# Folding the first sample's adapter before the plan is known, with the table, x and the first weights let in behind its first pieces

## The chip, the cores and the metric

The kernel runs on one core of a Trainium2 chip. The metric is the device time of one execution in microseconds (us). Engines: TensorE (PE, with its weight loads PEld), VectorE (DVE), ScalarE (ACT), GpSimd (POOL) and SyncE (SP, which only issues transfers here).

## What is computed

Two adapter layers with residuals on 64 samples of 64 channels by 1024 columns, all in float32:

```
x = x + L0_ffn(L0_cond(x))
x = x + L1_ffn(L1_cond(x))

L0_cond: y = einsum('bct,bcd->bdt', x, weights[condition])     # 64 x 64 mix of the channels, per sample, 16 tables
L0_ffn:  y @ W_base.T + b_base + top-2 routed low-rank experts (8 experts of rank 16) of y
L1_cond: w = weight[adapter_ids]; z = einsum('bsi,boi->bso', x, w)   # a 1024 x 1024 matrix per sample, 8 of them
L1_ffn:  16 * softmax-scored low-rank experts (8 of rank 16) of z, router with bias br
```

The ids of L1_cond lie between 3 and 7, so at most five of its eight matrices ("adapters") are used; here all five are.

## The kernel before

**Folding.** L1's matrix is only ever used through the 128 rows of A and the 8 rows of the router. So the kernel first multiplies each used adapter by these 136 columns (`ag1`) and keeps the result (`folded`). One adapter comes in 8 pieces (units) of 512 KB; a unit is 8 float32 matmuls of 136 columns, which the trace records as 16 passes (L391). Units go through a ring of eight buffers (`stage`), one semaphore each (`unit_landed`). TensorE counts finished units in `unit_done`, ScalarE copies each from one of two PSUM banks to `folded` (L511) and counts in `unit_copied`; TensorE may begin a unit when the one two before it has been copied.

**The plan.** Which adapters are folded, and how many, is data. VectorE works it out in 11 small steps from the adapter ids (L543 to L559, counted by `plan_step`): `plan[0:8]` lists the used adapters in rising order, `plan[8]` their number. `adapters_in_use` (L203) waits for the plan and loads the number into a register; SP, TensorE and ScalarE each run a loop of that length, and load the adapter's number in it (`adapter_at`).

**The start, queue by queue.** SP issues the adapter ids, `ag1`, the first rows of x (L229), then waits for the plan and issues the units (L240), each when its buffer's last unit is done. ScalarE issues both halves of the condition table (L412), `br_rows` (L413) and the condition ids (L414); it then waits for all four (`small_landed`, 64), loads two condition numbers (L417) and copies their 64 x 64 weights to `wc` (L426). TensorE starts with `make_yT(0, 0)` (L286: 8 matmuls, recorded as 16 passes), the first mix of the main path, and then folds. ScalarE and VectorE make the high and low part of the mixed y (L434, L567). GpSimd loads L0's weights w0 in 10 pieces of 464 KB and two more pieces of 512 KB (L741, `load_side`) through two buffers; VectorE splits each into high and low part (L713, L715; `side_lo` counts). Behind these GpSimd loads the bias rows (L749).

**The main path.** After the fold, TensorE runs 32 tiles of two samples each (`iteration`): three products per weight tile (L273 to L275), the mix of the next tile, transposes (L320) and the folded adapter (L332). The order on each engine is written out by hand; every wait is a semaphore count.

The change touches the SP block, the TensorE block before its loop over the tiles (`make_yT`, the fold at L386 to L395), the ScalarE issues at L411 to L414 and its fold loop at L501 to L514, the plan steps on VectorE, VectorE's loop over the side pieces (L709 to L716) and GpSimd's first issues (L743).

Of the kernel before, what the change touches and what calls it, by code (L numbers as in the profile page):

```python
# [50 lines left out]
def build(nc, x, cond_ids, adapter_ids, w_cond, w0, bias, b0, w1, ag1, b1, br, out):  # L51
    with ExitStack() as ctx:  # L52
        def sb(name, shape, dt):
            return ctx.enter_context(nc.sbuf_tensor(name, shape, dt))
# [55 lines left out]
        used_before = scratch[:, 712:720]  # L110
        used_no = scratch[:, 720:728]
        plan_f = scratch[:, 728:737]
        plan = sb("plan", [1, EXPERTS + 1], I32)


# [72 lines left out]
        lwT_lo_done = sem("lwT_lo_done")  # L188
        out_done = sem("out_done")
        final_done = sem("final_done")  # L190
        PLAN_STEPS = 11
        ROUTE_STEPS = 11
        SCORE_STEPS = 7

# [8 lines left out]
        def adapters_in_use(eng):  # L203

            eng.wait_ge(plan_step, PLAN_STEPS)
            return eng.value_load(plan[0:1, EXPERTS:EXPERTS + 1], min_val=1, max_val=EXPERTS)

        def adapter_at(eng, n):
            return eng.value_load(plan[0:1, bass.ds(n, 1)], min_val=0, max_val=EXPERTS - 1)
# [15 lines left out]
        @block.sync  # L225
        def _(sp):
            def load_x(q, r):
                s = r % RING
                sp.dma_start(ring[:, s, :], x[bass.ds(4 * q + r, 1), :, :].rearrange("a p n -> (a p) n")  # L229
                             ).then_inc(x_landed[s], 16)  # L230

            sp.dma_start(ids[:, SAMPLES:], adapter_ids).then_inc(ids_landed, 16)
            sp.dma_start(ag1_raw[:, :, :].rearrange("p k n -> p (k n)"), ag1).then_inc(ag1_landed, 16)
            load_x(0, 0)
            in_use = adapters_in_use(sp)
            with sp.Fori(0, in_use) as n:
                e = adapter_at(sp, n)
                for c in range(KC):
                    sp.wait_ge(unit_done, KC * n + c + 1)
                    sp.dma_start(stage[:, c, :], w1[bass.ds(KC * e + c, 1), :, :].rearrange("a p n -> (a p) n")  # L240
                                 ).then_inc(unit_landed[c], 16)

            def store_out(q, r):
                s = r % RING
                sp.wait_ge(final_done, 8 * q + 2 * r + 2)
                sp.dma_start(out[bass.ds(4 * q + r, 1), :, :].rearrange("a p n -> (a p) n"), ring[:, s, :]
                             ).then_inc(stored[s], 16)

            for r in range(1, RING):
                load_x(0, r)  # L250

            def iteration(q, r, last=False):

                store_out(q, r - 2)
                if not last:

                    sp.wait_ge(stored[(r - 2) % RING], 16 * q + 16 * ((r - 2) // RING + 1))
                    load_x(q, r + 2)

            with sp.Fori(0, (TILES - 4) // 4) as q:  # L260
                for r in range(2, 6):
                    iteration(q, r)
            for r in range(TILES - 2, TILES + 2):
                iteration(0, r, last=True)
            for s in range(RING):
                sp.wait_ge(stored[s], 16 * TILES // RING)
# [3 lines left out]
        def _(pe):  # L270
# [6 lines left out]
            def make_yT(q, r, batch):  # L277
                later = not isinstance(q, int)
                if batch == 0:
                    pe.wait_ge(x_landed[r % RING], 16 * q + 16 * (r // RING + 1))  # L280
                    pe.wait_ge(wc_done, 8 * q + 2 * r + 2)
                    if r >= 3 or later:

                        pe.wait_ge(lg_done, 8 * q + 2 * (r - 3) + 2)
                for c in range(batch * KC // 2, (batch + 1) * KC // 2):
                    mm = pe.matmul(turn_ps[batch][:, (c % 4) * P:(c % 4 + 1) * P],  # L286
                                   ring[:, r % RING, c * P:(c + 1) * P], wc[:, :],
                                   start=True, stop=True, skip_group_check=True)
                mm.then_inc(yT_done, 1)
# [47 lines left out]
            def iteration(q, r, l0=True, l1=True, l1_out=True, ahead=True):  # L337
# [37 lines left out]
                    pe.transpose(low_ps[:, 0:P], lw[:, :], identity[:, :]).then_inc(lwT_done, 1)  # L375
                if l0:
                    pe.wait_ge(hwT_lo_done, 4 * q + r + 1)
                    for g in range(3):
                        delta(g).then_inc(main_done, 1)

            pe.wait_ge(const_set, 6)
            make_yT(0, 0, 0)
            make_yT(0, 0, 1)
            in_use = adapters_in_use(pe)
            pe.wait_ge(ag1_landed, 16)
            with pe.Fori(0, in_use) as n:  # L386
# [7 lines left out]
            pe.wait_ge(unit_copied, KC * in_use + BANKS)  # L394
            pe.wait_ge(side_lo, len(sides))  # L395
# [12 lines left out]
        @block.scalar  # L408
        def _(act):

            for half in range(2):  # L411
                act.dma_start(cond_table[half * CH:(half + 1) * CH, :, :], w_cond).then_inc(small_landed, 16)  # L412
            act.dma_start(br_rows[:, :], br.partition_broadcast(P)).then_inc(small_landed, 16)  # L413
            act.dma_start(ids[:, 0:SAMPLES], cond_ids).then_inc(small_landed, 16)  # L414
# [62 lines left out]
            def iteration(q, r, l0=True, l1=True, ahead=True, ahead2=True, loaded=None):  # L477
# [20 lines left out]
                if l0:  # L498
                    adapter_high(q, r, adapters)

            act.wait_ge(small_landed, 64)  # L501
            act.wait_ge(const_set, 6)
            cond(0, 0, cond_nos(0, 0))
            yT_high(0, 0)
            cond(0, 1, cond_nos(0, 1))
            in_use = adapters_in_use(act)
            with act.Fori(0, in_use) as n:
                e = adapter_at(act, n)
                for c in range(KC):
                    act.wait_ge(unit_done, KC * n + c + 1 + STAGE)  # L510
                    act.copy(folded[:, bass.ds(e, 1), c, :].rearrange("p a n -> p (a n)"),  # L511
                             main_ps[c % BANKS][:, 0:HG]).then_inc(unit_copied, 1)
            loaded = cond_nos(0, 2), adapter_nos(0, 0)
            act.wait_ge(unit_copied, KC * in_use + BANKS)  # L514
# [11 lines left out]
        def _(dve):  # L526
# [7 lines left out]
            def plan_after(instruction, step):  # L534
# [13 lines left out]
            plan_after(dve.tensor_tensor(lower[:, :, :], e_cols, e_rows, ALU.is_lt), 4)  # L548
            plan_after(dve.tensor_tensor(lower[:, :, :], lower[:, :, :],
                                         used[:, :].unsqueeze(1).to_broadcast(over_e), ALU.mult), 5)  # L550
            plan_after(dve.reduce_sum(used_before[:, :], lower[:, :, :], AX.X), 6)
            plan_after(dve.tensor_tensor(used_no[:, :], used[:, :], expert_no[0:1, :], ALU.mult), 7)
            plan_after(dve.tensor_tensor(pairs[:, :, :], used_before[:, :].unsqueeze(1).to_broadcast(over_e),
                                         e_rows, ALU.is_equal), 8)
            plan_after(dve.tensor_tensor(pairs[:, :, :], pairs[:, :, :],
                                         used_no[:, :].unsqueeze(1).to_broadcast(over_e), ALU.mult), 9)
            dve.reduce_sum(plan_f[:, 0:EXPERTS], pairs[:, :, :], AX.X)
            plan_after(dve.reduce_sum(plan_f[:, EXPERTS:], used[:, :], AX.X), 10)
            plan_after(dve.tensor_copy(plan[:, :], plan_f[:, :]), 11)  # L559

            def yT_low(q, r):
                if r >= 2 or not isinstance(q, int):
# [143 lines left out]
                        dve.wait_ge(main_done, 12 * q + 3 * r + g + 1)  # L706
                        add_base(q, r, g)

            yT_low(0, 0)  # L709
            for n, (width, _, hi, lo) in enumerate(sides):  # L710
                raw = side_raw[n % 2][:, 0:width]
                dve.wait_ge(side_landed[n % 2], 16 * (n // 2 + 1))
                dve.tensor_copy(hi, raw).then_inc(side_hi, 1)  # L713
                dve.wait_ge(side_hi, n + 1)
                dve.tensor_tensor(lo, raw, hi, ALU.subtract).then_inc(side_lo, 1)  # L715
# [15 lines left out]
        def _(pool):  # L731
# [7 lines left out]
            def load_side(n):  # L739
                width, src, _, _ = sides[n]  # L740
                pool.dma_start(side_raw[n % 2][:, 0:width], src).then_inc(side_landed[n % 2], 16)  # L741

            load_side(0)  # L743
            load_side(1)
            for n in range(2, len(sides)):
# [81 lines left out]
```

## Time and profile before

| | us |
|---|---|
| median of 3 runs | 766.86 (766.81 to 767.2) |
| profiled execution, its own time | 765.97 |
| its span, first to last instruction | 763.8 |
| TensorE busy in the span | 737.2 (97%) |
| VectorE, GpSimd, ScalarE busy | 396.9, 251.0, 202.9 |

The span lies 2.2 us under the time of its own execution, and that execution 0.9 us under the median. A line such as `14.00 3.50 PE L286 ... x16` of the timeline gives start, length, engine, line and operation, and how many instructions were merged; what stands in brackets is the idle time before it and what ended it. SPq, ACTq and POOLq are the engines' queues, where transfers are issued and registers loaded.

### The profile page before, as it was taken

To read this page: it belongs to the slowest core of one execution; us is meant where nothing else is said; L and a number is where in the kernel's file an instruction comes from. 1 tells how busy PE (TensorE), PEld (TensorE's weight loads), DVE (VectorE), ACT (ScalarE), POOL (GpSimd) and SP (SyncE) were. 2 spreads that over 40 slices of the span, in tenths; PEclk is the share of its full clock that TensorE was granted. 3 is DMA by queue.
4 is the path that set the end of the run, shared out by engine and by line. 5 is a ranking of instruction groups with operands and counts; after the bars stand their busy time and mean duration, and the time that the engine had idled before them with its cause. 6 is when DMAs were issued, how large, how long until landed. Compare 5 with 4: busy or idle time off the path is not lost.

```text
span 763.8 us, 14260 instructions
## 1 busy us (share of the span) xinstructions
PE 737.2 (97%) x4768; PEld 719.1 (94%) x4768; DVE 396.9 (52%) x1198; ACT 202.9 (27%) x490; POOL 251.0 (33%) x150
## 2 busy tenths in 40 slices
PE   2999999999999999999999999999999999999993
PEld 2999999999999999999999999999999999999992
DVE  2442035665556555555556665555555555566653
ACT  1111123332222232222323322222322223233220
POOL 1111043333333333333333333333333333333332
PEclk9999999999999999999999999999999999999995
DMA  9999400101111111111101111111111111011001
GB/s 330 358 397 361 151 1 30 55 32 53 56 55 55 55 55 55 55 55 55 55 31 51 35 47 55 55 55 55 55 55 55 55 55 55 34 49 44 13 28 55
DMA packets 16677, 62.16 MB, mean 81 GB/s; under 512 B 2068, under 2 KB 2068, under 8 KB 16660
## 3 DMA queue, kind: packets, MB, share of 16 engines
q1 hardware_dynamic: 15122, 55.09, 19.5%
q0 software_dynamic: 1232, 6.33, 2.3%
q10 hardware_dynamic: 306, 0.53, 0.3%
q8 instruction: 9, 0.15, 0.1%
q14 instruction: 8, 0.07, 0.0%
HBM read 45.16 MB, written 16.78 MB: 81 GB/s over the span
## 4 chain that ended last, share of the span: by engine, by line
PE 96%; DMA 1%; POOLq 1%; ACT 0%; DVE 0%; ACTq 0%; issue 0%; POOL 0%; DVEq 0%
PE main_ps L273 20%; PE main_ps L274 20%; PE main_ps L275 20%; PE main_ps L391 10%; PE turn_ps L286 8%; PE low_ps L332 4%; PE turn_ps L332 4%; PE turn_ps L320 4%; PE out_ps L273 2%; PE out_ps L274 2%; PE out_ps L275 2%; DMA ids<-in_cond_ids 1%; POOLq L52 1%; PE low_ps L375 1%; PE out_ps L369 0%
## 5 line engine op out<-in xcount | busy, mean ns | idle before, releaser
L273 PE MATMUL main_ps<-w_lo,yT 128*128 128x386 f32 (+1 forms) x768 | 271.3, 353 | 0.0
L274 PE MATMUL main_ps<-w_hi,yT 128*128 128x386 f32 (+1 forms) x768 | 260.4, 339 | 0.0
L275 PE MATMUL main_ps<-w_hi,yT 128*128 128x386 f32 (+1 forms) x768 | 260.2, 339 | 0.0
L768 POOL TENSOR_TENSOR adapter<-folded,adapter 128x1088 fp32r<-128x1088 f32 x64 | 160.5, 2529 | 18.6 <-issue 18.6
L273 PEld LDWEIGHTS main_ps<-w_lo,yT 128*128 128x128 f32 x768 | 145.2, 189 | 0.1
L274 PEld LDWEIGHTS main_ps<-w_hi,yT 128*128 128x128 f32 x768 | 145.2, 189 | 0.0
L275 PEld LDWEIGHTS main_ps<-w_hi,yT 128*128 128x128 f32 x768 | 144.5, 188 | 0.0
L764 POOL TENSOR_TENSOR wait_col<-zero_cols 128x1 f32<-128x1 f32 x32 | 6.2, 193 | 367.9 <-ACT adapter L444 367.9
L585 DVE COPY hg<-main_ps 128x136 f32<-128x136 f32 x32 | 9.6, 299 | 168.7 <-PE main_ps L275 168.7
L757 POOL TENSOR_TENSOR ring<-ring,bias_rows 128x1024 f32<-128x1024 f32 x32 | 76.3, 2384 | 52.3 <-PE turn_ps L286 46.0
L434 ACT CAST yT<-turn_ps 128x512 fp32r<-128x512 f32 x64 | 37.5, 586 | 190.8 <-PE turn_ps L286 188.6
L286 PEld LDWEIGHTS turn_ps<-wc,ring 128*128 128x128 f32 x512 | 67.8, 195 | 17.2 <-issue 14.0
L286 PE MATMUL turn_ps<-wc,ring 128*128 128x128 f32 x512 | 68.9, 279 | 14.4 <-ACT wc L426 14.0
L391 PE MATMUL main_ps<-ag_raw,stage 128*128 128x136 f32 x640 | 74.3, 279 | 0.0
L391 PEld LDWEIGHTS main_ps<-ag_raw,stage 128*128 128x128 f32 x640 | 74.2, 190 | 0.0
L444 ACT CAST adapter<-folded 128x1088 fp32r x64 | 67.5, 1105 | 0.1
L573 DVE TENSOR_TENSOR x1T<-turn_ps,x1T 128x512 fp32r<-128x512 f32 x64 | 41.2, 685 | 46.7 <-ACT x1T L453 46.7
L567 DVE TENSOR_TENSOR yT<-turn_ps,yT 128x512 fp32r<-128x512 f32 x64 | 43.9, 686 | 30.4 <-ACT yT L434 30.4
L453 ACT CAST x1T<-turn_ps 128x512 fp32r<-128x512 f32 x64 | 34.5, 591 | 54.7 <-PE turn_ps L320 54.7
L679 DVE TENSOR_TENSOR ring<-ring,main_ps 128x250 f32<-128x250 f32 (+2 forms) x96 | 46.7, 507 | 4.1 <-PE main_ps L275 4.1
L581 DVE TENSOR_TENSOR ring<-ring,out_ps 128x512 f32<-128x512 f32 x64 | 44.0, 687 | 7.1 <-PE out_ps L275 2.3
L332 PE MATMUL low_ps<-adapter,x1T 128*128 128x272 f32 x256 | 38.2, 292 | 4.4 <-POOL adapter L768 4.4
(93 smaller groups left out, 775.3 us busy)
## 6 DMA issues: line engine op xcount, KB each, us to landing
stage<-in_w SPq DMA_DIRECT2D x40, 512.0 KB, 6.4
ring<-in_x SPq DMA_DIRECT2D x32, 512.0 KB, 3.3
out<-ring SPq DMA_DIRECT2D x32, 512.0 KB, 2.6
y<-in_w POOLq DMA_DIRECT2D x5, 464.0 KB, 6.3
bias_rows<-in_w POOLq DMA_DIRECT2D x5, 464.0 KB, 6.5
ag_raw<-in_ag SPq DMA_DIRECT2D x1, 544.0 KB, 5.0
cond_table<-in_w_cond ACTq DMA_DIRECT2D x2, 256.0 KB
y<-in_b POOLq DMA_DIRECT2D x1, 512.0 KB, 6.7
```

The costliest lines, as they stand in the source:

```text
L273: pe.matmul(dst, st_hi, mv_lo, start=start, stop=False, skip_group_check=True)
L274: pe.matmul(dst, st_lo, mv_hi, start=False, stop=False, skip_group_check=True)
L275: return pe.matmul(dst, st_hi, mv_hi, start=False, stop=stop, skip_group_check=True)
L286: mm = pe.matmul(turn_ps[batch][:, (c % 4) * P:(c % 4 + 1) * P], ring[:, r % RING, c * P:(c + 1) * P], wc[:, :], start=True, stop=True, sk ...
L332: mm = pe.matmul(bank[:, 0:2 * HG], x1T[:, k, b, :, :].rearrange("p h n -> p (h n)"), adapter[:, k, b, :, :].rearrange("p h n -> p (h n)") ...
L391: mm = pe.matmul(main_ps[c % BANKS][:, 0:HG], stage[:, c, oc * P:(oc + 1) * P], ag1_raw[:, oc, :], start=(oc == 0), stop=(oc == KC - 1))
L444: act.copy(adapter[:, :, b, 0, :], folded[:, bass.ds(e, 1), :, :].rearrange("p a k n -> p (a k) n")).then_inc(adapter_hi_done, 1)
L567: dve.tensor_tensor(yT[r % 2][:, 1, cols], turn_ps[b][:, :], yT[r % 2][:, 0, cols], ALU.subtract).then_inc(yT_lo_done, 1)
L581: dve.tensor_tensor(row, row, out_ps[b][:, :], ALU.add).then_inc(final_done, 1)
L679: dve.tensor_tensor(row, row, main_ps[g][:, a0 - a:b - a], ALU.add).then_inc(x1_done, 1)
L757: pool.tensor_tensor(row, row, bias_rows[:, :], ALU.add).then_inc(xb_done, 1)
L768: pool.tensor_tensor(adapter[:, :, b, 1, :], folded[:, bass.ds(e, 1), :, :].rearrange("p a k n -> p (a k) n"), adapter[:, :, b, 0, :], ALU ...
```

## The change

SP, ScalarE and TensorE no longer wait for the plan before the first adapter. A new `first_adapter` reads the first sample's adapter id straight from the landed ids. SP issues that adapter's 8 units at once, with the first rows of x behind the fourth. TensorE folds it first, then does the first mix, then waits for the plan and loops over the other adapters from 1. The plan marks the first adapter as not to be listed again (two more steps), counts the others plus one (`is_le` in place of `is_lt` shifts the places by one), and takes at least 2 (one more step): 14 steps.

ScalarE now issues the condition ids and `br_rows` first, and the two halves of the table only when unit 0 has landed. It takes units 0 to 3, waits for the table, copies the weights for the first mix, takes units 4 to 7, and makes the high part of y and the second mix's weights. GpSimd's side pieces wait for unit 0 too. VectorE makes the low part of the first y behind the fourth side piece. TensorE's wait for the side pieces ahead of the first tile is split: 10 there, all 12 ahead of `delta` in the first tile.

```
+        def first_adapter(eng):
+            eng.wait_ge(ids_landed, 16)
+            return eng.value_load(ids[0:1, SAMPLES:SAMPLES + 1], min_val=0, max_val=EXPERTS - 1)
 # SP
-            load_x(0, 0)
-            in_use = adapters_in_use(sp)
-            with sp.Fori(0, in_use) as n:
+            e = first_adapter(sp)
+            for c in range(KC):
+                load_unit(e, c)
+                if c == 3:
+                    load_x(0, 0)
+            total = adapters_in_use(sp)
+            with sp.Fori(1, total) as n:
 # TensorE
-            pe.wait_ge(const_set, 6)
-            make_yT(0, 0, 0)
-            make_yT(0, 0, 1)
-            in_use = adapters_in_use(pe)
-            pe.wait_ge(ag1_landed, 16)
-            with pe.Fori(0, in_use) as n:
+            pe.wait_ge(ag1_landed, 16)
+            fold(0)
+            pe.wait_ge(const_set, 6)
+            make_yT(0, 0, 0)
+            make_yT(0, 0, 1)
+            total = adapters_in_use(pe)
+            with pe.Fori(1, total) as n:
+                fold(n)
+            pe.wait_ge(unit_copied, KC * total + BANKS)
+            pe.wait_ge(side_lo, W0_PIECES)
 ...
+                    if first:
+                        pe.wait_ge(side_lo, len(sides))
 # ScalarE
+            act.dma_start(ids[:, 0:SAMPLES], cond_ids).then_inc(small_landed, 16)
+            act.dma_start(br_rows[:, :], br.partition_broadcast(P)).then_inc(small_landed, 16)
+            act.wait_ge(unit_landed[0], 16)
             for half in range(2):
                 act.dma_start(cond_table[half * CH:(half + 1) * CH, :, :], w_cond).then_inc(small_landed, 16)
 ...
+            e = first_adapter(act)
+            total = adapters_in_use(act)
+            for c in range(KC // 2):
+                take_unit(0, e, c)
             act.wait_ge(small_landed, 64)
             act.wait_ge(const_set, 6)
             cond(0, 0, cond_nos(0, 0))
+            for c in range(KC // 2, KC):
+                take_unit(0, e, c)
             yT_high(0, 0)
             cond(0, 1, cond_nos(0, 1))
+            with act.Fori(1, total) as n:
 # VectorE
-            yT_low(0, 0)
             for n, (width, _, hi, lo) in enumerate(sides):
+                if n == 4:
+                    yT_low(0, 0)
 # GpSimd
+            pool.wait_ge(unit_landed[0], 16)
             load_side(0)
             load_side(1)
```

## Rows read from the trace of the kernel before

**Rows 1.** The chain that ended last, shares of the span by engine
```profile
PE 96%; DMA 1%; POOLq 1%; ACT 0%; DVE 0%; ACTq 0%; issue 0%; POOL 0%; DVEq 0%
```

**Rows 2.** That chain in order of time, 0 to 92.5 us: start, length, what
```profile
2.66 7.95 DMA ids<-in_cond_ids
...
10.63 0.49 ACTq L417
...
11.40 0.30 ACTq L417
...
14.00 3.50 PE turn_ps L286 x16
17.51 74.15 PE main_ps L391 x640
```

**Rows 3.** Timeline of the start: start, length, engine, line, operation, count
```profile
1.20 0.37 SPq L233 DMA_DIRECT2D ag_raw<-in_ag  x1
...
2.32 0.32 DVE L543 CAST folded<-ids 1x64 f32<-1x64 int32 x1 [1.15 <-DMA ids<-in_adapter_ids]
...
5.82 0.16 DVE L559 CAST plan<-folded 1x9 int32<-1x9 f32 x1
7.80 50.99 SPq L240 DMA_DIRECT2D stage<-in_w  x30
...
11.96 0.33 SPq L240 DMA_DIRECT2D stage<-in_w  x1
...
12.05 1.28 ACT L426 ACT_TABLE_LOAD   x1 [11.92 <-issue]
...
18.77 0.63 DVE L713 CAST w_hi<-y 128x928 fp32r<-128x928 f32 x1
19.43 1.12 DVE L715 TENSOR_TENSOR w_lo<-y,w_hi 128x928 fp32r<-128x928 f32 x1
...
20.85 0.54 POOL L741 DMA_DIRECT2D y<-in_w  x1 [17.66 <-DVE w_lo L715]
...
21.39 0.33 SPq L240 DMA_DIRECT2D stage<-in_w  x1
```

**Rows 4.** Stretches: from:to, length, busy by engine, PEclk, DMA share, GB/s
```profile
8.00:10.00 2.00, 0.00 (x0) 0.00 (x0) 0.00 (x0) 0.00 (x0) 0.00 (x0) 1.00 1.03 406
...
36.00:40.00 4.00, 4.00 (x37) 4.00 (x36) 2.18 (x3) 0.67 (x3) 0.54 (x1) 1.00 1.02 410
```

**Rows 5.** Transfers issued at 7.80, 11.96, 19.54, 20.85, 21.39: size, us to landing
```profile
stage<-in_w SPq DMA_DIRECT2D x1, 512.0 KB, 4.3
...
stage<-in_w SPq DMA_DIRECT2D x1, 512.0 KB, 9.2
...
stage<-in_w SPq DMA_DIRECT2D x1, 512.0 KB, 3.3
...
y<-in_w POOLq DMA_DIRECT2D x1, 464.0 KB, 4.9
...
stage<-in_w SPq DMA_DIRECT2D x1, 512.0 KB, 5.1
```

**Rows 6.** Timeline around the end of the fold
```profile
64.80 1.23 DVE L715 TENSOR_TENSOR b_lo<-bias_rows,b_hi 128x1024 fp32r<-128x1024 f32 x1
...
77.54 1.29 SPq L229 DMA_DIRECT2D ring<-in_x  x3
...
92.09 1.16 PE L286 MATMUL turn_ps<-wc,ring 128*128 128x128 f32 x8 [0.45 <-ACT folded L511]
```

**Rows 7.** Stretches, TensorE alone: busy, (passes that touch it), PEclk, DMA share, GB/s
```profile
15.00:16.00 1.00, 1.00 (x6) 1.00 1.03 414
...
18.00:19.00 1.00, 1.00 (x11) 1.00 1.00 401
```

**Rows 8.** The tail: timeline of TensorE, and a stretch as in rows 4
```profile
748.69 2.15 PE L332 MATMUL low_ps<-adapter,x1T 128*128 128x272 f32 x8 [4.44 <-POOL adapter L768]
...
748.00:753.00 5.00, 3.97 (x16) 3.68 (x16) 1.47 (x4) 0.00 (x0) 0.59 (x1) 0.50 0.00 0
```

More of the change, by code:

```diff
@@ L112, in build @@
         plan_f = scratch[:, 728:737]
+        not_first = scratch[:, 744:752]
         plan = sb("plan", [1, EXPERTS + 1], I32)
@@ L190, in build @@
         final_done = sem("final_done")
-        PLAN_STEPS = 11
+        PLAN_STEPS = 14
         ROUTE_STEPS = 11
@@ L205, in adapters_in_use @@
             eng.wait_ge(plan_step, PLAN_STEPS)
-            return eng.value_load(plan[0:1, EXPERTS:EXPERTS + 1], min_val=1, max_val=EXPERTS)
+            return eng.value_load(plan[0:1, EXPERTS:EXPERTS + 1], min_val=2, max_val=EXPERTS)
+        def first_adapter(eng):
+            eng.wait_ge(ids_landed, 16)
+            return eng.value_load(ids[0:1, SAMPLES:SAMPLES + 1], min_val=0, max_val=EXPERTS - 1)
         def adapter_at(eng, n):
@@ L230, in load_x, with load_unit @@
                              ).then_inc(x_landed[s], 16)
+            def load_unit(e, c):
+                sp.dma_start(stage[:, c, :], w1[bass.ds(KC * e + c, 1), :, :].rearrange("a p n -> (a p) n")
+                             ).then_inc(unit_landed[c], 16)
             sp.dma_start(ids[:, SAMPLES:], adapter_ids).then_inc(ids_landed, 16)
             sp.dma_start(ag1_raw[:, :, :].rearrange("p k n -> p (k n)"), ag1).then_inc(ag1_landed, 16)
-            load_x(0, 0)
-            in_use = adapters_in_use(sp)
-            with sp.Fori(0, in_use) as n:
+            e = first_adapter(sp)
[5 more added lines that the diff above has]
+            with sp.Fori(1, total) as n:
                 e = adapter_at(sp, n)
@@ L239, in _ @@
                     sp.wait_ge(unit_done, KC * n + c + 1)
-                    sp.dma_start(stage[:, c, :], w1[bass.ds(KC * e + c, 1), :, :].rearrange("a p n -> (a p) n")
-                                 ).then_inc(unit_landed[c], 16)
+                    load_unit(e, c)
             def store_out(q, r):
@@ L377, in iteration, with fold @@
                     pe.wait_ge(hwT_lo_done, 4 * q + r + 1)
+                    if first:
+                        pe.wait_ge(side_lo, len(sides))
                     for g in range(3):
                         delta(g).then_inc(main_done, 1)
-            pe.wait_ge(const_set, 6)
-            make_yT(0, 0, 0)
-            make_yT(0, 0, 1)
-            in_use = adapters_in_use(pe)
-            pe.wait_ge(ag1_landed, 16)
-            with pe.Fori(0, in_use) as n:
+            def fold(n):
                 for c in range(KC):
@@ L393, in _ @@
                     mm.then_inc(unit_done, 1)
-            pe.wait_ge(unit_copied, KC * in_use + BANKS)
-            pe.wait_ge(side_lo, len(sides))
+            pe.wait_ge(ag1_landed, 16)
[8 more added lines that the diff above has]
+            pe.wait_ge(side_lo, W0_PIECES)
             pe.wait_ge(yT_lo_done, 2)
@@ L409, in _ @@
         def _(act):
+            act.dma_start(ids[:, 0:SAMPLES], cond_ids).then_inc(small_landed, 16)
+            act.dma_start(br_rows[:, :], br.partition_broadcast(P)).then_inc(small_landed, 16)
+            act.wait_ge(unit_landed[0], 16)
             for half in range(2):
                 act.dma_start(cond_table[half * CH:(half + 1) * CH, :, :], w_cond).then_inc(small_landed, 16)
-            act.dma_start(br_rows[:, :], br.partition_broadcast(P)).then_inc(small_landed, 16)
-            act.dma_start(ids[:, 0:SAMPLES], cond_ids).then_inc(small_landed, 16)
             def cond_nos(q, r):
@@ L499, in iteration, with take_unit @@
                     adapter_high(q, r, adapters)
+            def take_unit(n, e, c):
+                act.wait_ge(unit_done, KC * n + c + 1 + STAGE)
+                act.copy(folded[:, bass.ds(e, 1), c, :].rearrange("p a n -> p (a n)"),
+                         main_ps[c % BANKS][:, 0:HG]).then_inc(unit_copied, 1)
+            e = first_adapter(act)
+            total = adapters_in_use(act)
+            for c in range(KC // 2):
+                take_unit(0, e, c)
             act.wait_ge(small_landed, 64)
@@ L503, in _ @@
             cond(0, 0, cond_nos(0, 0))
+            for c in range(KC // 2, KC):
+                take_unit(0, e, c)
             yT_high(0, 0)
             cond(0, 1, cond_nos(0, 1))
-            in_use = adapters_in_use(act)
-            with act.Fori(0, in_use) as n:
+            with act.Fori(1, total) as n:
                 e = adapter_at(act, n)
                 for c in range(KC):
-                    act.wait_ge(unit_done, KC * n + c + 1 + STAGE)
-                    act.copy(folded[:, bass.ds(e, 1), c, :].rearrange("p a n -> p (a n)"),
-                             main_ps[c % BANKS][:, 0:HG]).then_inc(unit_copied, 1)
+                    take_unit(n, e, c)
             loaded = cond_nos(0, 2), adapter_nos(0, 0)
-            act.wait_ge(unit_copied, KC * in_use + BANKS)
+            act.wait_ge(unit_copied, KC * total + BANKS)
             iteration(0, 0, l1=False, loaded=loaded)
@@ L547, in _ @@
             plan_after(dve.reduce_max(used[:, :], asks[:, :, :], AX.X), 3)
-            plan_after(dve.tensor_tensor(lower[:, :, :], e_cols, e_rows, ALU.is_lt), 4)
+            plan_after(dve.tensor_scalar(not_first[:, :], expert_no[0:1, :], ids_f[:, 0:1], None,
+                                         ALU.not_equal), 4)
+            plan_after(dve.tensor_tensor(used[:, :], used[:, :], not_first[:, :], ALU.mult), 5)
+            plan_after(dve.tensor_tensor(lower[:, :, :], e_cols, e_rows, ALU.is_le), 6)
             plan_after(dve.tensor_tensor(lower[:, :, :], lower[:, :, :],
-                                         used[:, :].unsqueeze(1).to_broadcast(over_e), ALU.mult), 5)
-            plan_after(dve.reduce_sum(used_before[:, :], lower[:, :, :], AX.X), 6)
-            plan_after(dve.tensor_tensor(used_no[:, :], used[:, :], expert_no[0:1, :], ALU.mult), 7)
+                                         used[:, :].unsqueeze(1).to_broadcast(over_e), ALU.mult), 7)
+            plan_after(dve.reduce_sum(used_before[:, :], lower[:, :, :], AX.X), 8)
+            plan_after(dve.tensor_tensor(used_no[:, :], used[:, :], expert_no[0:1, :], ALU.mult), 9)
             plan_after(dve.tensor_tensor(pairs[:, :, :], used_before[:, :].unsqueeze(1).to_broadcast(over_e),
-                                         e_rows, ALU.is_equal), 8)
+                                         e_rows, ALU.is_equal), 10)
             plan_after(dve.tensor_tensor(pairs[:, :, :], pairs[:, :, :],
-                                         used_no[:, :].unsqueeze(1).to_broadcast(over_e), ALU.mult), 9)
+                                         used_no[:, :].unsqueeze(1).to_broadcast(over_e), ALU.mult), 11)
             dve.reduce_sum(plan_f[:, 0:EXPERTS], pairs[:, :, :], AX.X)
-            plan_after(dve.reduce_sum(plan_f[:, EXPERTS:], used[:, :], AX.X), 10)
-            plan_after(dve.tensor_copy(plan[:, :], plan_f[:, :]), 11)
+            plan_after(dve.reduce_sum(plan_f[:, EXPERTS:], used[:, :], AX.X), 12)
+            plan_after(dve.tensor_scalar(plan_f[:, EXPERTS:], plan_f[:, EXPERTS:], 1.0, 2.0, ALU.add, ALU.max), 13)
+            plan_after(dve.tensor_copy(plan[:, :], plan_f[:, :]), 14)
             def yT_low(q, r):
```

## The prediction

> **What bounds the kernel now.** I began with the chain that ended last, by engine: TensorE holds 96% of it [rows 1], so a microsecond counts only where TensorE's line has a hole or a slow stretch. In order of time that chain [rows 2] has one large hole that the change touches, its start: nothing runs on TensorE until 14.00 us, because the condition ids land only after 7.95 us behind the condition table, two register loads follow, then ScalarE's table load and the mix's weight copy. Then come the first mix (3.50 us) and 74.15 us of folding without a hole: 40 pieces (16 passes each), so 1.85 us a piece, ending at 91.66 us. The reader should next see in the timeline of the start [rows 3] that SP had the adapter ids at 2.32 us, yet issued the first piece of w1 only at 7.80 us: it waited for the plan (5.82 + 0.16 = 5.98 us) and did two register loads. Last I read the transfers: from 8 us on they run at 406 to 410 GB/s in the stretches shown [rows 4], which I take for the ceiling. Eight pieces queued with nothing beside them landed from 7.80 + 4.3 = 12.1 to 11.96 + 9.2 = 21.2 us, so one per 1.29 us [rows 3, 5].
>
> **The new start.** After the change TensorE's first work is piece 0 of the first sample's adapter. It needs ag1, issued at 1.20 us as before, and the piece. SP sees the ids at 2.32 us [rows 3]; one register load takes 11.40 - 10.63 = 0.77 us [rows 2] and the address and issue some 0.2 us, so the piece is issued at 3.3 us. Upper bound for that step: the old 7.80 - 5.98 = 1.82 us with two loads and the loop's entry, which gives 4.1. A lone piece lands in 3.3 us; the first piece of before, with others in flight, took 4.3 [rows 5]. Only ag1 is ahead now, and by the lone price it lands at 4.6 and leaves room, so I take 3.3: TensorE starts at **6.6 us** (6.4 to 8.4, by 3.06 + 3.3 and 4.1 + 4.3) in place of 14.00, a gain of **7.4 us**.
>
> **What stays on TensorE's line.** The same 640 passes, 74.15 us. The mix moves behind piece 7 and still takes its time, but full speed there is 1.16 us for 8 passes [rows 6] where the first 16 took 3.50. That is no gain: the half-speed stretch lies at the beginning of activity (6 passes touch the microsecond from 15, 11 that from 18 [rows 7]), so it now falls on piece 0, which takes about 3.4 us in place of 1.85. Old excess 3.50 - 2 x 1.16 = 1.2, new excess 1.55; I cost the swap at 0 (bounds -0.4 to +0.4).
>
> **The new wait: pieces 1 to 7.** Before, eight pieces were landing while TensorE did something else. Now it eats one per 1.85 us from 6.6 us on, and the piece 0 signal releases at the same instant both halves of the table (ACT) and two pieces of w0 (POOL). Without any stall TensorE wants piece 4 at 6.6 + 3.4 + 3 x 1.85 = 15.55 and piece 7 at 21.1. In SP's queue five loads (pieces 1 to 3, x, piece 4) at 1.29 follow piece 0: 13.05; piece 7 at 16.9. To this comes what the others take: the table, 0.5 MB, 1.29; each w0 piece 464/512 x 1.29 = 1.17 (bounds 0, if SP's older queue goes first, and 1.8, as the piece issued at 21.39 behind a w0 load of 20.85 took 5.1 in place of 3.3 [rows 5]). Two w0 pieces are ahead of piece 4: 13.05 + 1.29 + 2.34 = 16.7, 1.1 late. Two more get in before piece 7, since the first ones land about 5 us after their issue near 7 [rows 5] and DVE frees their buffers 0.63 + 1.12 us later [rows 3]: 16.9 + 1.29 + 4 x 1.17 = 22.9, 1.8 late. The largest lateness is the stall: **1.8 us** (0 to 16.9 + 1.29 + 7.2 - 21.1 = 4.3). I take the middle price, as the ceiling of [rows 4] allows no better when all queues hold work. After piece 7 the mix gives the transfers some 2 us without a piece eaten, and steady need (512 KB per 1.85 us and 464 KB per about 4.1) is just under 410 GB/s, so I add nothing, at most 1 us.
>
> **Edits that I cost at nothing, and their cover.**
> - *Three more plan steps on DVE* (some 0.2 us each, plan at 6.7 us): SP asks for the plan only after eight issues (about 8 us), TensorE after piece 7. If that cover were gone they would cost 0.7.
> - *ACT's order.* It now copies pieces 0 to 3, then waits for the table, copies weights for the mix, then pieces 4 to 7. TensorE may run to piece 5 before it needs the copy of piece 4; it wants piece 6 at 19.25. From landing to weights before: 10.63 to 14.00, 3.4 us with a table load of which 1.28 is now spent earlier, at piece 0's copy; with the copy itself some 2.4. So a table landed by 16.8 is free; I expect 13 to 15. The table load at piece 0 (done near 10.0, copy at 11.6) must end before piece 2 at 11.85: 0.2 us of cover.
> - *First low half of y (DVE) behind four w0 pieces.* DVE may wait there until the mix is made (about 27 us). Behind it are the later w0 pieces and, through POOL, their loads and the bias; the last low half ended at 64.80 + 1.23 us, 25 us ahead of need [rows 6], and DVE now starts on its first piece some 6 us earlier than 18.77.
> - *Wait for 10 instead of 12 side pieces, and the load of x behind piece 3*: same cover; x rows 1 to 3 are issued behind the last pieces as before (77.54 against the mix at 92.09 [rows 6]).
> - *adapters_in_use of at least 2*: here the plan holds five adapters (640 passes of 16 per piece, 8 pieces each), so no adapter is folded twice.
>
> **Sum.** In the profiled execution 765.97 - 7.4 + 1.8 = 760.4. It lies 0.9 under the median 766.86; from the median: 766.86 - 5.6 = **761.2 us**. Everything behind the fold moves along unchanged.
>
> **Rivals.**
> 1. *The pieces keep ahead* (stall under 0.7): SP's seven pieces are issued 3 to 8 us and mostly queued before the others are let in; if the transfers go by age, piece 7 at 16.9 is early. Against it speaks the 5.1 for 3.3 of [rows 5]. 766.86 - 7.4 = 759.5. The Trainium skill, "DMA: Bandwidth & Descriptors", "Queues, rings and completion order", says that each transfer engine takes turns between the queues that hold work; by that rule this rival gives way to the forecast, and the 5.1 agrees.
> 2. *Heavier contention*: each w0 piece costs 1.8 and the start slips by up to 1 us: 766.86 - 7.4 + 4.3 = 763.8, up to 765.3.
> 3. *The wait moves to ACT*: the table is now issued at about 6.7 us instead of first of all, and competes with eight pieces; with its four pieces copied, ACT stands before it and TensorE stops at piece 6. Free up to a landing at 16.8; at 24.2 the whole gain is gone: 766.9. Before, ids behind the table landed 7.95 us after issue [rows 2], which would be 15; so little speaks for it.
> 4. *Slower*: TensorE's clock. The granted clock was 0.50 after TensorE had waited 4.44 us [rows 8]. If short waits for pieces keep it at the lower of its levels (1.2 GHz) through the first adapter, each of pieces 1 to 7 takes 3.7 instead of 1.85 and the mix 3.5 instead of 1.9: + 14.6, no stall then: 766.86 - 7.4 + 14.6 = 774. It decides from four pieces on (4 x 1.85 = 7.4). Against it: the first rise came after some 3 us of unbroken passes, and pieces 0 to 3 can run unbroken here. The Trainium skill, "TensorE: Matmul & The Clock Gate", "HAM oscillation", describes just this: matmul bursts separated by waits for DMA that start slow every time; no gap that I expect here is near the 4.44 of the trace.
>
> **How the numbers follow.** Forecast 761.2 (760.4 to 762.9): 0.48. Rival 1 (759.2 to 760.4): 0.20. Rival 2 (762.9 to 765.3): 0.18. Rival 3: 0.07. Rival 4: 0.07. The range 759.2 to 764.8 holds the first two and most of rival 2, some 0.82. A measurement of this kernel can tell about 0.2%, 1.5 us, from no change; the first three lie beyond that, so faster 0.86, same 0.07, slower 0.07.
>
> **What would show it.** TensorE's first pass near 6.6 us on piece 0; the first unit copy on ACT near 10 behind its table load; idle time of TensorE before some of pieces 4 to 7 that ends with a piece's landing and sums to 1.8; the mix without a wait at about 25 us; a last fold pass near 86. Wrong if the first pass comes after 8.4, if TensorE waits on ACT's copy at piece 6, or if the microseconds gained come back as a slow clock or as waits for pieces of the second adapter.

## The result, and the profile after

| | before | after |
|---|---|---|
| median, us | 767.03 (6 runs, 766.65 to 767.89) | 763.92 (6 runs, 763.57 to 764.91) |
| profiled execution, us | 765.97 | 764.91 |
| its span, us | 763.8 | 763.1 |

The ratio is 0.9963, interval [0.9953, 0.9974]: 3.1 us faster by the medians, where 5.6 was forecast. The profiled execution of after is the longest of its six, so its trace shows less gain than the median: the mix that follows the fold starts at 90.54 in place of 92.09 us [rows 6], 1.55 us earlier, and 0.65 of it is left in the span. From that mix to the last instruction the trace of before takes 671.7 us and that of after 672.6; all fourteen traces of this document lie between 671.7 and 672.9 there. What is behind the fold is thus unchanged to about 1 us, and what makes this spread stays open.

Shares of the chain that ended last, after; the line that answers to [rows 1]:

```profile
PE 95%; DMA 2%; POOLq 1%; DVE 0%; SPq 0%; ACT 0%; issue 0%; POOL 0%; ACTq 0%; DVEq 0%
```

A transfer now holds 2% of it, 15 us. The chain in order of time, after, 0 to 95 us (start, length, what), answers to [rows 2]:

```profile
2.19 0.46 SPq L211
...
6.26 15.02 DMA stage<-in_w
...
21.32 7.68 PE main_ps L400 x64
29.00 1.78 PE turn_ps L298 x16
30.78 59.32 PE main_ps L400 x512
...
90.54 1.16 PE turn_ps L298 x8
```

This is the main reading: TensorE's new start is not on the chain at all. The chain runs from SP's register load through its issues to one transfer, issued at 6.26 and landed 15.02 us later, and only from there on TensorE. That transfer is piece 4 of the first adapter. From piece 4 to the second mix nothing is lost: 64 passes in 7.68 us (1.92 a piece), the mix 1.78, 512 passes in 59.32 (1.85 a piece).

The timeline of the start, after (answers to [rows 3]):

```profile
2.27 0.18 DVE L572 CAST folded<-ids 1x64 f32<-1x64 int32 x1 [1.10 <-DMA ids<-in_adapter_ids]
...
3.15 1.99 SPq L238 DMA_DIRECT2D stage<-in_w  x4
...
9.26 10.15 PE L400 MATMUL main_ps<-ag_raw,stage 128*128 128x136 f32 x64 [9.26 <-DMA stage<-in_w]
...
13.35 1.28 ACT L523 ACT_TABLE_LOAD   x1 [13.22 <-PE main_ps L400]
...
18.59 0.64 DVE L751 CAST w_hi<-y 128x928 fp32r<-128x928 f32 x1 [12.17 <-DMA y<-in_w]
...
21.32 7.68 PE L400 MATMUL main_ps<-ag_raw,stage 128*128 128x136 f32 x64 [1.90 <-DMA stage<-in_w]
```

TensorE folds pieces 0 to 3 from 9.26 us, then stands 1.90 us for piece 4. Transfers issued at 3.15 (piece 0), 4.75 (piece 3) and 6.26 (piece 4), after, with us to landing, answer to [rows 5]:

```profile
stage<-in_w SPq DMA_DIRECT2D x1, 512.0 KB, 6.0
...
stage<-in_w SPq DMA_DIRECT2D x1, 512.0 KB, 8.3
...
stage<-in_w SPq DMA_DIRECT2D x1, 512.0 KB, 15.0
```

Landings: 9.2, 13.0, 21.3. Pieces 0 to 3 come 1.28 apart, as before; between pieces 3 and 4, with x, the table and two w0 pieces among them, lie 8.24 us. Stretches of after (columns as in [rows 4]; the last two are DMA share and GB/s):

```profile
10.00:12.00 2.00, 2.00 (x11) 2.00 (x10) 0.00 (x0) 0.00 (x0) 0.71 (x2) 1.00 1.03 422
...
16.00:18.00 2.00, 2.00 (x20) 2.00 (x19) 0.00 (x0) 0.39 (x2) 0.00 (x0) 1.00 1.05 291
...
21.00:23.00 2.00, 1.68 (x14) 1.69 (x15) 1.46 (x2) 0.49 (x2) 0.22 (x1) 1.00 1.02 410
```

The transfer engines are as busy at 16 us (share 1.05) as at 10 and 21, but move 291 GB/s in place of 410 to 422. That is what I had not priced.

### The profile page after: what moved, and what is told of

It is laid out like the page before. It is cut to its first block, busy times and chain, and to the rows that moved or that the text cites. A ratio compares the mean times of both kernels' runs of the same rounds, so it can differ in the third digit from the quotient of the medians.

```text
span 763.1 us, 14239 instructions
## 1 busy us (share of the span) xinstructions
PE 738.4 (97%) x4768; PEld 720.1 (94%) x4768; DVE 397.5 (52%) x1201; ACT 202.7 (27%) x490; POOL 251.0 (33%) x150
## 3 DMA queue, kind: packets, MB, share of 16 engines
q1 hardware_dynamic: 15122, 55.09, 19.4%
## 4 chain that ended last, share of the span: by engine, by line
PE 95%; DMA 2%; POOLq 1%; DVE 0%; SPq 0%; ACT 0%; issue 0%; POOL 0%; ACTq 0%; DVEq 0%
PE main_ps L285 20%; PE main_ps L286 20%; PE main_ps L287 20%; PE main_ps L400 9%; PE turn_ps L298 8%; PE low_ps L344 4%; PE turn_ps L344 4%; PE turn_ps L332 4%; PE out_ps L285 2%; DMA stage<-in_w 2%; PE out_ps L286 2%; PE out_ps L287 2%; POOLq L52 1%; PE low_ps L387 0%; PE out_ps L381 0%
## 5 line engine op out<-in xcount | busy, mean ns | idle before, releaser
L400 PE MATMUL main_ps<-ag_raw,stage 128*128 128x136 f32 x640 | 77.3, 285 | 11.2 <-DMA stage<-in_w 11.2
L400 PEld LDWEIGHTS main_ps<-ag_raw,stage 128*128 128x128 f32 x640 | 76.8, 195 | 11.3 <-issue 9.2
```

## The experiments

All are edits of the changed kernel. "Second mix" is the start of the 8 passes behind the fold (before 92.09, after 90.54); ratios are to the kernel before on the same chip.

| run | ratio, interval | median us | piece 0, piece 4 landed | idle before piece 4 | second mix |
|---|---|---|---|---|---|
| after | 0.9963 [0.9953, 0.9974] | 763.92 | 9.2, 21.3 | 1.90 | 90.54 |
| e11 nothing held | 1.0009 [1.0000, 1.0018] | 767.31 | 14.0, 22.3 | 0 | 93.05 |
| e3 table first | 0.9954 [0.9941, 0.9967] | 764.10 | 10.8, 19.4 | 0 | 90.50 |
| e1 br_rows late | 0.9965 [0.9951, 0.9979] | 765.26 | 7.4, 20.4 | 3.27 | 91.33 |
| e4 warm | 0.9977 [0.9968, 0.9986] | 765.46 | 8.1, 20.0 | 3.36 | 92.15 |
| e2 w0 late | 0.9917 [0.9904, 0.9929] | 761.17 | 7.8, 17.4 | 0 | 86.63 |
| e5 table wide | 0.9932 [0.9918, 0.9946] | 761.76 | 8.2, 18.2 | 0 | 87.93 |
| e6 two sources | one run | 765.31 | 7.6, 20.4 | 2.28 | 91.22 |
| e7 wide, w0 late | 0.9927 [0.9913, 0.9940] | 761.14 | 8.1, 15.8 | 0 | 86.43 |
| e8 the same, warm | 0.9904 [0.9889, 0.9919] | 759.55 | 8.3, 16.0 | 0 | 85.30 |
| e9 e8, br_rows late | 0.9914 [0.9899, 0.9929] | 759.68 | 7.5, 15.6 | 0 | 85.23 |
| e10 e8, w1 touched | 0.9904 [0.9889, 0.9919] | 759.41 | 8.1, 15.7 | 0 | 85.32 |
| e12 e9, x last, 15 warm | 0.9896 [0.9879, 0.9912] | 759.00 | 7.0, 13.7 | 0 | 84.17 |

### Holding the other transfers back: e11, e3

```
# e11: neither wait for unit 0            # e3: only ScalarE's wait is gone
-            act.wait_ge(unit_landed[0], 16)
-            pool.wait_ge(unit_landed[0], 16)     (e11 alone)
```

> One part alone: the first adapter is folded without the plan and the mix comes behind it, but nothing is held back: the table halves and the first two w0 pieces go out at the start as before. Theory A (the table slows whatever runs beside it, and bytes ahead of piece 0 count): piece 0 lands near 12 to 13, TensorE starts 1 to 2 us ahead of the 14.00 of before, no stall in the first adapter, ratio 0.997 to 0.999; so holding them back is worth about 1 us in the changed kernel, and could be worth 4. Theory B (holding back is what brought the stall and nothing else): ratio 0.994 or less.

> One part undone: the two halves of the table are issued at the start again (behind the ids and br_rows, without a wait for unit 0); w0 still waits. Theory A (contention is a sum of bytes, it only changes place): piece 0 lands 1.3 to 2 us later, the stall before piece 4 shrinks by the same, ratio to before 0.996. Theory B (the three kinds of transfer together are what is slow, 290 in place of 410 GB/s): piece 0 lands 1.3 to 2 us later, and the stall of 1.90 is gone, with w0 and pieces at full rate: net 0 to 1 us faster than the changed kernel, ratio 0.995 to 0.996. If holding the table back is what the gain rests on: ratio 0.998 or more.

TensorE in the first adapter, timeline of e11:

```profile
14.11 17.39 PE L400 MATMUL main_ps<-ag_raw,stage 128*128 128x136 f32 x128 [14.11 <-DMA stage<-in_w]
```

With nothing held back, piece 0 takes 10.9 us and TensorE starts at 14.11, no earlier than with the mix first (14.00 [rows 2]). Folding without the plan alone is worth nothing: ratio 1.0009, where the first theory had piece 0 at 12 to 13 us and a little gain. So the gain of the change rests on what it lets in later. With the table alone first (e3), TensorE starts at 10.87, has no stall, and ends the fold where after does: start and stall are exchanged one for the other. e3 and e11 differ by the wait of w0 alone (0.9954 against 1.0009), so with the table first it is that wait which brings the whole gain, and holding the table back as well adds nothing (0.9963). The two theories of e3 forecast nearly the same and are not told apart by it. Holding the table back and letting w0 go was not run.

### Who is in front of piece 4: e2, e5, e6

```
# e2: w0 waits for the first adapter's last piece
-            pool.wait_ge(unit_landed[0], 16)
+            pool.wait_ge(unit_landed[7], 16)
# e5: the table in one transfer to 128 partitions (the input holds it twice, small_landed 48)
-            for half in range(2):
-                act.dma_start(cond_table[half * CH:(half + 1) * CH, :, :], w_cond).then_inc(small_landed, 16)
+            act.dma_start(cond_table[:, :, :], w_cond).then_inc(small_landed, 16)
# e6: two halves still, the second from its own copy
+                act.dma_start(cond_table[half * CH:(half + 1) * CH, :, :],
+                              w_cond[half * CH:(half + 1) * CH, :, :]).then_inc(small_landed, 16)
```

> Question: who makes piece 4 late (TensorE idle 1.90 us before it)? Here GpSimd's w0 pieces wait for unit 7 of the first adapter in place of unit 0, the table stays behind unit 0. Theory A (the three together use up the ceiling, as predicted): x and piece 4 have only the table beside them, the stall falls to under 0.6, time about 1.5 us under the changed kernel, ratio to before 0.994 to 0.995. Theory B (the table's 64-partition halves alone slow all transfers): stall stays above 1.2, ratio 0.996. If instead the late w0 pieces make pieces of the second adapter late, the stall comes back there and the time is that of the changed kernel.

> One thing changed against the changed kernel: the table goes out as one transfer to 128 partitions (from an input that holds it twice) in place of two halves of 64 partitions read from the same rows; same bytes. Theory A (the halves are what slows everything that runs beside them: 4 KB packets took about 240 in place of 160 ns and the sum fell to 265 to 290 GB/s): packets stay near 160 and 288 ns and 410 GB/s, so piece 4 lands 1.5 to 2 us earlier relative to piece 0, the stall of 1.90 falls under 0.7; ratio to before 0.993 to 0.995. Theory B (any third queue beside two others slows them): rates as before, stall 1.5 to 2.5, ratio 0.996.

> Splits the cause inside the table: still two transfers of 64 partitions each, but the second reads its own copy of the table in memory. If both halves reading the same rows is what is slow: 410 GB/s in the stretch in which the table moves. If it is the 64 partitions: 265 to 290 GB/s there, as in the changed kernel, and piece 4 lands 7 to 8.5 us behind piece 3.

Stretches of e2 (columns as above), while the table runs beside the pieces alone, and after it:

```profile
13.00:15.00 2.00, 2.00 (x19) 1.94 (x18) 0.00 (x0) 0.85 (x3) 0.00 (x0) 1.00 1.03 262
17.00:19.00 2.00, 2.00 (x19) 2.00 (x19) 0.00 (x0) 0.27 (x1) 0.00 (x0) 1.00 1.04 416
```

Without w0 beside them, table and pieces together move only 262 GB/s. Piece 3 lands at 11.73 and piece 4 at 17.36: 5.63 us for x, piece 4 and the table. x and the piece cost 2 x 1.28, so the table costs **3.1 us**, not the 1.29 of its bytes: the rate is that of e2's second theory, which was wrong about the stall. TensorE has none, and the gain doubles to 6.3 us. In part that is a better start: in this trace piece 0 landed 1.3 us earlier than in after's, and the second mixes lie 3.9 us apart. The late w0 cost nothing: GpSimd's first bias addition, the last in that line, starts at 82.54, 4 us ahead of the second mix.

The table in one transfer to 128 partitions, same bytes, everything released as in after: stretch of e5 in which all three queues work, and its TensorE:

```profile
13.00:15.00 2.00, 2.00 (x13) 2.00 (x13) 0.00 (x0) 0.94 (x2) 0.00 (x0) 1.00 1.02 415
```

```profile
8.29 18.10 PE L400 MATMUL main_ps<-ag_raw,stage 128*128 128x136 f32 x128 [8.29 <-DMA stage<-in_w]
```

415 GB/s, and the stall is gone. Pieces 3 and 4 land at 12.06 and 18.17, 6.11 us apart: with 2 x 1.28 for x and the piece, 3.55 are left for the table and two w0 pieces, where the prediction had 3.63. Without w0 beside it (e7) the wide table costs 1.28, as pieces 3 and 4 land at 12.00 and 15.84. So the price by bytes holds for the wide table and for w0, and fails for the halves. The same stretch with two halves from separate copies (e6):

```profile
13.00:15.00 2.00, 2.00 (x17) 2.00 (x17) 0.00 (x0) 0.58 (x3) 0.00 (x0) 1.00 1.01 261
```

261 GB/s, in one execution, so it is not the source read twice. What is left is the destination, 64 partitions at a time, or that there are two transfers; but SP's queue holds several 128-partition pieces at once at 422 GB/s (after, 10 to 12 us), which speaks against the number. Two table transfers to 128 partitions each were not run, and no run here shows why the halves are slow. The single packets in the traces show how it spreads to the others (median ns of one packet in a microsecond):

```
                        piece of w1 (4 KB)   table (4 KB)   w0 (7.4 KB)
after, from 14 us              254               231            408
e5, from 13 us                 159               159            288
```

Every queue's packets get half as long again while the halves move. The Trainium skill, "DMA: Bandwidth & Descriptors", "Rules for kernel authors", advises against two transfers to disjoint partition halves because they serialize, and for one of 128 partitions. The traces agree with the advice (261 and 415 GB/s), and show besides that the halves cost the transfers beside them. All else as in after, the table's form is worth 763.92 to 761.76 by the medians (0.9963 to 0.9932).

### What an earlier start is worth: e1, e4

```
# e1: br_rows behind the table            # e4 (WARM = 18): ahead of TensorE's wait for ag1
+            pe.wait_ge(const_set, 6)
+            for _ in range(WARM):
+                pe.matmul(low_ps[:, 0:P], identity[:, :], identity[:, :], start=True, stop=True, skip_group_check=True)
```

> Question: why did piece 0 land 6.0 us after its issue (3.15 to 9.17) where a lone piece took 3.3? Theory A: the router bias br_rows, 128 writes of 32 bytes, now goes out at 1.34 us just ahead of piece 0 and holds some transfer engines back; here it is issued behind the two halves of the table, so piece 0 should land near 6.6 and TensorE start near 6.7, 2.5 us earlier than 9.26, with the stall before piece 4 at 1.5 to 2.5: about 2 us under the changed kernel, ratio to before 0.993 to 0.994. Theory B: the first transfers of an execution are slow whatever goes with them: piece 0 still lands after 8.5, ratio 0.996. Of the second theory's kind is also that br_rows behind the table lengthens the wait for the table; then ScalarE would hold TensorE at piece 6.

> Added to the changed kernel: 18 matmuls of the identity with itself into a bank that is not in use yet, before TensorE waits for ag1 (their result is never read). Question: what does the half-speed stretch cost, which lasted from 9.26 to about 14.4 us in the changed kernel against 14.0 to 17.1 before? Theory A: TensorE runs at full speed when piece 0 lands, so pieces 0 and 1 take 1.85 us each in place of 4.1 and 2.5: 2.8 us earlier at piece 2, but then piece 4 is waited for by as much longer (it lands at 21.3 whatever TensorE does), so the end moves by under 0.3 us: ratio 0.996. Theory B (landing of pieces does not bind so hard): ratio 0.993. If theory A holds the stall before piece 4 measures about 4.7 us.

TensorE in the first adapter, timelines of e1, e4 (behind the first two pieces) and e6 (behind the wait):

```profile
7.46 9.71 PE L400 MATMUL main_ps<-ag_raw,stage 128*128 128x136 f32 x64 [7.46 <-DMA stage<-in_w]
20.44 9.35 PE L400 MATMUL main_ps<-ag_raw,stage 128*128 128x136 f32 x64 [3.27 <-DMA stage<-in_w]
```

```profile
12.74 3.94 PE L401 MATMUL main_ps<-ag_raw,stage 128*128 128x136 f32 x32 [0.61 <-ACT folded L527]
20.04 10.57 PE L401 MATMUL main_ps<-ag_raw,stage 128*128 128x136 f32 x64 [3.36 <-DMA stage<-in_w]
```

```profile
20.42 9.26 PE L400 MATMUL main_ps<-ag_raw,stage 128*128 128x136 f32 x64 [2.28 <-DMA stage<-in_w]
```

e1 and e4 begin earlier, and neither is faster than after. TensorE is through pieces 0 to 3 at 17.17 and 16.68 in place of 19.41 us, but piece 4 lands at 20.4 and 20.0: of the 2.2 and 2.7 us, 1.4 and 1.5 become a longer stall, and 0.9 and 1.3 are that piece 4 itself landed earlier in these executions. The first theory of e4 had that, with wrong sizes: a stall of 4.7 and no loss. The first theory of e1 missed: piece 0 landed at 7.4, not near 6.6, and the 2 us did not come.

The longer stall does harm besides: pieces 4 to 7 take 9.35 and 10.57 us in place of 7.68, because TensorE's clock fell. Two stretches of e1 behind the stall (PEclk is the third column from the right):

```profile
20.50:21.40 0.90, 0.90 (x8) 0.90 (x9) 0.87 (x2) 0.00 (x0) 0.00 (x0) 1.00 1.01 401
...
21.50:24.80 3.30, 3.30 (x17) 3.30 (x16) 0.45 (x1) 0.76 (x3) 0.54 (x1) 0.50 1.04 419
```

After 3.27 us of waiting the passes run at full speed for about 1 us, and then the granted clock is 0.50, the 1.2 GHz level. In e4, after 3.36 us, it is 0.50 as soon as TensorE resumes (26 passes in the 5.9 us from 20.1). After 1.90 us (the changed kernel) it did not fall: 31 passes in the 3.6 us from 21.4. Around the 2.28 us of e6 it did: 14 passes in the 3.3 us from 20.3, at 0.50. The Trainium skill, "TensorE: Matmul & The Clock Gate", "HAM oscillation", tells of matmul bursts that start slow behind waits for DMA. The trace of e4 agrees; in e1 the slow part came about 1 us into the burst. In e4 ScalarE also holds TensorE for 0.61 us at piece 2, as its ACT_TABLE_LOAD (1.28 us) stands in front of the first copy: the cover of 0.2 us that the prediction named, used up by faster pieces.

### Without the stall: e7, e8, e9, e10, e12

```
# e7: e2 and e5 together       # e8: e7 and the 18 matmuls of e4
# e9: e8, br_rows behind the table
# e10: e8, and SP first loads 512 bytes of 16 rows of every adapter:
+            sp.dma_start(y32[0:16, 0:8 * 128].rearrange("p (e n) -> p e n", e=EXPERTS),
+                         w1[:, 0:16, 0:128].rearrange("(e c) p n -> p e c n", c=KC)[:, :, 0, :]
+                         ).then_inc(touched, 16)
# e12: e9 with 15 matmuls, and
-                if c == 3:
+                if c == KC - 1:
                     load_x(0, 0)
```

> The wide table together with w0 waiting for unit 7. In the run with w0 late alone TensorE had no stall left in the first adapter, so theory A (only the stall counts, an earlier piece 4 is worth nothing once it is early enough): the time of that run, 761.2, ratio 0.991 to 0.992. Theory B (table traffic also costs at other places): 1 us less, ratio 0.990.

> The last one plus 18 identity matmuls before TensorE's first wait. In the changed kernel they moved nothing, because piece 4 was waited for. Theory A (now pieces are early, so the half-speed stretch of about 4 us at the start is on the path): 1.5 to 2 us less than without them, about 759.3, ratio 0.989. Theory B: pieces 1 to 4 bind again at full speed, a stall of 1 us or more returns and the clock falls with it: 761 or more, ratio 0.992.

> On the fastest version so far (wide table, w0 behind unit 7, identity matmuls first; piece 0 landed at 8.33 there) br_rows goes out behind the table. Question: what makes piece 0 take 5.2 us where a lone piece took 3.3? If the 128 writes of 32 bytes in front of it: it lands at 7.4 or earlier, 0.8 us less in time, ratio 0.988 to 0.989. If it is only that the first 4 KB packets of w1 are slow (about 1.2 us each at 4.1 to 5 us): it lands at 8.0 to 8.5, ratio 0.990.

> On the fastest version so far, SP also loads, ahead of the first unit, 512 bytes each of 16 rows of every adapter into a buffer that is overwritten later (not used). If the first reads of w1 are slow because nothing there has been read before: the slow packets move to this small load, piece 0 lands at 7.2 or earlier, ratio 0.987 to 0.989. If the slow packets have another cause (br_rows, or the start itself): piece 0 lands at 8.0 to 8.8, as one more issue of 0.4 us stands in front of it, ratio 0.990 to 0.991.

> Wide table, w0 behind unit 7, br_rows behind the table, 15 instead of 18 identity matmuls (so that they end before piece 0 lands) and x behind piece 7 instead of piece 3. Question: is TensorE's start now worth its own time, if no piece is late? Theory A: piece 0 lands near 7.5, TensorE starts there, piece 4 lands near 14.2 ahead of its need at 15, no stall: 0.7 to 0.9 us less than the version with 18 matmuls and x behind piece 3 (759.55), ratio 0.989. Theory B: something else late in the first adapter takes it back (x for the mix, ScalarE's copies, the table): ratio 0.990 to 0.992 and an idle stretch of TensorE before the mix or piece 6.

TensorE in the first adapter, timelines of e7, e8 and e12:

```profile
8.22 16.67 PE L400 MATMUL main_ps<-ag_raw,stage 128*128 128x136 f32 x128 [8.22 <-DMA stage<-in_w]
```

```profile
8.42 15.34 PE L401 MATMUL main_ps<-ag_raw,stage 128*128 128x136 f32 x128 [0.49 <-issue]
```

```profile
7.39 15.21 PE L401 MATMUL main_ps<-ag_raw,stage 128*128 128x136 f32 x128
```

e7 is e2 again, as expected: once piece 4 is early enough, earlier is worth nothing. e8 is the other half of e4's test: the same 18 matmuls that gained nothing in front of a stall take 1.6 us off when there is none (761.14 to 759.55, same chip).

e9 and e10 ask about piece 0. With br_rows ahead it took 4.4 to 6.0 us (eight traces: after, e2, e4 to e8, e10), with br_rows behind 3.8 to 4.4 (e1, e9, e12). On the same chip that is 4.2 against 4.7 and 5.0 (e1; e2, e4), and 4.4 against 5.0 (e9; e10): the 128 small writes hold it up by some 0.5 to 0.7. With the touch it took 5.0, as without. That does not settle whether the first reads of w1 are the slow ones, since the packets of the touch ran from 3.9 to 5.1 us and piece 0's first from 4.1, beside them and not behind. e9's time does not show the earlier landing (I expected 0.8 us less) because its 18 matmuls ended only after the piece had landed (TensorE starts at 8.09, piece 0 at 7.51); e12 narrows that (7.39 and 6.98), with the second mix 1.1 us ahead of e8's. Its ratio, 0.9896, is not told apart from e8's 0.9904 by these runs; either beats both kernels. All versions with the wide table take an input that holds the table twice; e2 does not need it.

## Why the prediction was right or wrong

*What bounds the kernel, and the sign*: right. TensorE's line decides, and the hole at its start got smaller.

*The new start, 6.6 us* (6.4 to 8.4): wrong. SP issued at 3.15 (3.3 forecast), but the piece took 6.0 us where I took the 3.3 of a lone piece later in the kernel [rows 5]. ag1 landed at 4.97, near the forecast. I had overlooked br_rows, which the change puts ahead of the table: its 128 writes now run from 3.5 to 5.1 us. By e1 and e9 that explains 0.5 to 0.7 us. Slow first packets were the rest: of the first 16 packets of 4 KB in after, 14 took 0.24 to 1.29 us, against 0.16 later; why stays open. (The lower bound's 3.06 stands in no row; 2.32 + 0.77 = 3.09 gives the same 6.4.) The 6.0 us are also bad luck of the traced execution, as the other traces with br_rows ahead have 4.4 to 5.2.

*The swap at 0*: off in size, without effect. The half-speed stretch lasted longer than before. TensorE in two stretches of after, answering to [rows 7]:

```profile
13.00:14.00 1.00, 1.00 (x7) 1.00 1.22 391
...
15.00:16.00 1.00, 1.00 (x11) 1.00 1.01 308
```

PEclk reads 1.00 in both, as in [rows 7], because the trace's record of the clock begins only with the rise (14.4 us here); the pace is read from the passes. They are still slow at 13 us, 4 us after the start. It costs nothing there, since pieces 0 to 3 lie in front of the wait for piece 4.

*The new wait, 1.8 us*: measured 1.90, and still **the step that failed**. I forecast piece 4 at 16.7; it landed at 21.3. Of these 4.6 us, 2.6 are piece 0's (9.2 in place of 6.6), which every later piece inherits, and 2.0 are the table and two w0 pieces: 8.24 - 2 x 1.28 = 5.7 us in place of 1.29 + 2.34 = 3.6. The mis-sized term is the table: 3.1 us in place of 1.29 (e2). The w0 term was right, as e5 shows: with the wide table, table and w0 together took 3.55 us, and the gain was 4.9 us by the medians, with a start at 8.29 and no stall. The middle price rested on a ceiling of 410 GB/s "when all queues hold work" [rows 4]; with the halves of the table among them it is 291.

That the stall came out near 1.8 is luck: TensorE wanted piece 4 at 19.41 and not at 15.55, so two delays, of 3.9 and 4.6 us, nearly cancelled. It also stands whole before piece 4, where I had 1.1, and 0.7 more up to piece 7 behind two further w0 pieces. Pieces 5 to 7 landed 1.28 apart (22.55, 23.83, 25.10) and were not waited for, as the third w0 piece was issued only at 20.68. Read from piece 4 the miss is whole: the first adapter was to end at 21.1 + 1.85 + 1.8 = 24.75 and ended at 29.0, 4.25 us later; of 5.6 us, 1.35 would be left, and the trace has 1.55.

*Edits at nothing*: TensorE did not wait for the plan, for ScalarE at piece 6, or for the w0 pieces. Two reasons were wrong. The table's last packet ended at 20.2, not at 13 to 15, and past the 16.8 up to which it was to be free; it cost nothing because TensorE stood for piece 4 meanwhile. And VectorE's first w0 piece began at 18.59, not 6 us ahead of 18.77, as its transfer took 9 us; the cover behind it was long enough.

*Rivals*: the outcome is the second, 763.8 by heavier contention, with a wrong culprit (the table, not the price of w0) and a start that slipped by 2.7, not 1. The first and the third did not occur. The fourth, the clock, did not occur in the traced execution, but it is real: e1, e4 and e6 show it behind waits of 2.28 to 3.36 us, well under the 4.44 that I had held against it, and in e1 and e4 it takes back what the earlier start gives.

## What to carry to other kernels

When work is moved to the front of a kernel, follow the chain to the first piece that must wait for a transfer: everything ahead of that piece (an earlier start, a warm clock) is worth nothing until the transfer itself is earlier. Price transfers that overlap by their form as well as their bytes, and let in what is not needed soon behind the last piece that is, not behind the first. A stall of TensorE can have a second price, a clock that falls: here behind the stalls of 2.28 us and more.

## What the runs showed of the hardware that I had not expected

The two 64-partition transfers of the table cut what all queues together move from 410 to 422 down to 261 to 291 GB/s at full engine share, whether or not they read the same source; one 128-partition transfer of the same bytes does not (415 to 426). The first 512 KB piece of an execution took 3.8 to 6.0 us against 3.3 for a lone one later, in every trace in which the table was held back; a small load from the same tensor, issued ahead of it and moving beside it, did not help, and why its first packets are slow stays open. How long TensorE stays at half speed from its first pass differs between executions of like starts: 128 passes without a stall took 18.10 us in e5 (from 8.29) and 16.67 in e7 (from 8.22). The granted clock fell around a wait of 2.28 us in one trace and not after 1.90 in another.
